# Decoder layer: scores for the softmax maximum from four part products in 64 rows, two heads at once

## The diff under test

The products for the maximum are cut from six to four, so they fit 64 rows (XS). Even heads have them in rows 0 to 63, odd heads in rows 64 to 127; the two remaining products, which the scores for the exponentials still use, lie in the other half, with the rows of the maximum behind them: rows 96 and 97 for even heads, rows 32 and 33 for odd ones, whose rows 34 to 63 are cleared. A unit is now one query tile of an even and an odd head. The matmul for the exponentials takes 98 rows for even heads and 128 for odd heads. Loads go by even and odd heads: eight transfers instead of six for keys, ten instead of three for queries, four instead of two for a maximum. The split maximum is laid out by parity to match. Two more clearings on GpSimd (one of queries' rows behind the first head pair of self-attention, where `normalise(0)` is taken out of the loop) go with it; the semaphore counts follow.

```diff
@@ -30,7 +30,8 @@
 W = 64
 KW = W + P
 XD = D // H
-XS = 6 * XD
+XS = 4 * XD
+XM = (XS + 2 * XD, 2 * XD)
 HG = 4
 NG = H // HG
 NE = 8
...
@@ -337,18 +338,30 @@
                 sp.wait_ge(y_filled, hp * 2 * B)
                 sp.dma_start(wo[:, :], wo_in[hp]).then_inc(wo_loaded, 16)
 
+
+
             def load_keys(b, g):
-                hs = slice(HG * g, HG * (g + 1))
-                for seg, i in enumerate((0, 0, 0, 1, 1, 2)):
-                    src = scr_k[hs, i, :, bass.ds(b * S, S)].rearrange("h d t -> d h t")
-                    sp.dma_start(kp[XD * seg:XD * (seg + 1), hs, :], src).then_inc(split_loaded[g], 16)
+                for r in range(2):
+                    hs = slice(HG * g + r, HG * (g + 1), 2)
+                    src = scr_k.rearrange("h i d t -> (i d) h t")[:, hs, bass.ds(b * S, S)]
+                    for seg in range(2):
+                        row = XS * r + 2 * XD * seg
+                        sp.dma_start(kp[row:row + 2 * XD, hs, :], src[0:2 * XD]).then_inc(split_loaded[g], 16)
+                    for seg in range(2):
+                        row = XS * (1 - r) + XD * seg
+                        sp.dma_start(kp[row:row + XD, hs, :], src[2 * XD * seg:2 * XD * seg + XD]).then_inc(split_loaded[g], 16)
 
             def load_queries(b, g):
-                hs = slice(HG * g, HG * (g + 1))
-                for rows, parts in ((0, 3), (3 * XD, 2), (5 * XD, 1)):
-                    n = XD * parts
-                    src = scr_q.rearrange("h i d t -> (i d) h t")[0:n, hs, bass.ds(b * S, S)]
-                    sp.dma_start(qp[rows:rows + n, hs, :], src).then_inc(split_loaded[g], 16)
+                for r in range(2):
+                    hs = slice(HG * g + r, HG * (g + 1), 2)
+                    src = scr_q.rearrange("h i d t -> (i d) h t")[:, hs, bass.ds(b * S, S)]
+                    row = XS * r
+                    sp.dma_start(qp[row:row + 2 * XD, hs, :], src[0:2 * XD]).then_inc(split_loaded[g], 16)
+                    for seg, i in ((2, 1), (3, 0)):
+                        sp.dma_start(qp[row + XD * seg:row + XD * (seg + 1), hs, :], src[XD * i:XD * (i + 1)]).then_inc(split_loaded[g], 16)
+                    row = XS * (1 - r)
+                    for seg, i in enumerate((2, 0)):
+                        sp.dma_start(qp[row + XD * seg:row + XD * (seg + 1), hs, :], src[XD * i:XD * (i + 1)]).then_inc(split_loaded[g], 16)
 
             sp.wait_ge(zrow_ready, 1)
             sp.dma_start(xsort.rearrange("(j p) d -> p j d", p=P),
...
@@ -380,13 +393,16 @@
 
             def load_max(n, g):
                 sp.wait_ge(m2T_ready, n + 1)
-                for i in range(2):
-                    sp.dma_start(qp[XS + i:XS + i + 1, HG * g:HG * (g + 1), :], xmT[HG * i:HG * (i + 1), :]).then_inc(m_loaded, 16)
+                for r in range(2):
+                    for i in range(2):
+                        k = HG * r + 2 * i
+                        sp.dma_start(qp[XM[r] + i:XM[r] + i + 1, HG * g + r:HG * (g + 1):2, :], xmT[k:k + 2, :]).then_inc(m_loaded, 16)
 
             def load_w13(e, which):
                 dst, src = ((w1s, w1_in), (w3s, w3_in))[which]
                 sp.dma_start(dst[:, bass.ds(e, 1), :].rearrange("p e (c f) -> p (e c) f", c=DC), src[e]).then_inc(w13_loaded, 16)
 
+            sp.wait_ge(rows_cleared, 2)
             load_max(0, 0)
             wait_stored(2 * B * DC)
             with sp.Fori(0, B - 1) as b:
...
@@ -499,6 +518,15 @@
                         cur = pr[:, b % 2, t, :, W:]
                         inv = rinv[:, b % 2, 2 * t:2 * t + 2].unsqueeze(2).to_broadcast([P, 2, KW])
                         nc.gpsimd.tensor_tensor(cur, cur, inv, ALU.mult).then_inc(probs_ready, 1)
+
+            normalise(0)
+
+            pool.wait_ge(ctx_parts_ready, B * DC)
+            pool.wait_ge(probs_ready, QT * B)
+            nc.gpsimd.memset(qp[XM[1]:XS, 1::2, :], 0.0).then_inc(rows_cleared, 1)
+            pool.wait_ge(rows_cleared, 2)
+            with pool.Fori(1, HP) as hp:
+                normalise(hp)
 
 
             for m in range(B * DC):
...
@@ -1169,13 +1198,14 @@
             pair_steps(pe, pair_step, pair_finish)
 
             def cross_scores(n, g, u):
-                h, q2 = u // 2, u % 2
-                hh = HG * g + h
+
+                two, t = u // QT, u % QT
                 if u >= 2 or not isinstance(n, int) or n > 0:
                     pe.wait_ge(nmax_ready, 8 * n + u - 1)
-                for j in range(2):
-                    mm = nc.tensor.matmul(ps[:, 2 * (u % 2) + j, :], qp[0:XS, hh, (2 * q2 + j) * P:(2 * q2 + j + 1) * P],
-                                          kp[0:XS, hh, :], start=True, stop=True)
+                for r in range(2):
+                    hh, rows = HG * g + 2 * two + r, slice(XS * r, XS * (r + 1))
+                    mm = nc.tensor.matmul(ps[:, 2 * (u % 2) + r, :], qp[rows, hh, t * P:(t + 1) * P],
+                                          kp[rows, hh, :], start=True, stop=True)
                 mm.then_inc(xs_filled, 1)
 
             def turn_max(n, par, left=0):
...
@@ -1192,7 +1222,8 @@
                 k, h = u // HG, u % HG
                 if not isinstance(n, int) or n > 0 or u >= 2:
                     pe.wait_ge(ex_ready, 16 * n + u - 1)
-                mm = nc.tensor.matmul(ps[:, 4 + u % 2, :], kp[0:XS + 2, HG * g + h, k * P:(k + 1) * P], qp[0:XS + 2, HG * g + h, :],
+                rows = (XM[0] + 2, P)[h % 2]
+                mm = nc.tensor.matmul(ps[:, 4 + u % 2, :], kp[0:rows, HG * g + h, k * P:(k + 1) * P], qp[0:rows, HG * g + h, :],
                                       start=True, stop=True)
                 mm.then_inc(st_filled, 1)
 
```

More of the change, by code:

```diff
@@ L129, in decoder_layer @@
         xnm = sb("xnm", [P, 2, HG, QT])
-        xm2 = sb("xm2", [P, 2, 2, HG, QT], BF16)
+        xm2 = sb("xm2", [P, 2, 2, 2, HG // 2, QT], BF16)
         xmT = sb("xmT", [2 * HG, S], BF16)
@@ L193, in decoder_layer @@
         mask_zeroed, mask_cut, masks_ready = sem("mask_zeroed"), sem("mask_cut"), sem("masks_ready")
-        cross_zeroed, cross_consts_ready = sem("cross_zeroed"), sem("cross_consts_ready")
+        cross_zeroed, cross_consts_ready, rows_cleared = sem("cross_zeroed"), sem("cross_consts_ready"), sem("rows_cleared")
         before_filled, route_consts_ready, zrow_ready = sem("before_filled"), sem("route_consts_ready"), sem("zrow_ready")
@@ L467, in _ @@
             pool.wait_ge(cross_zeroed, 1)
-            nc.gpsimd.memset(kp[XS:XS + 2, :, :], 1.0).then_inc(cross_consts_ready, 1)
-            pool.wait_ge(cross_consts_ready, 1)
+            nc.gpsimd.memset(kp[XM[0]:XM[0] + 2, 0::2, :], 1.0).then_inc(cross_consts_ready, 1)
+            nc.gpsimd.memset(kp[XM[1]:XS, 1::2, :], 0.0).then_inc(rows_cleared, 1)
+            pool.wait_ge(rows_cleared, 1)
+            nc.gpsimd.memset(kp[XM[1]:XM[1] + 2, 1::2, :], 1.0).then_inc(cross_consts_ready, 1)
+            pool.wait_ge(cross_consts_ready, 2)
             nc.gpsimd.memset(vp[:, :, :, XD:XD + 1], 1.0).then_inc(cross_consts_ready, 1)
@@ L489, in _, with normalise @@
             pool.wait_ge(c_loaded, 16)
-            pool.wait_ge(cross_consts_ready, 2)
+            pool.wait_ge(cross_consts_ready, 3)
             values(0)
-            with pool.Fori(0, HP) as hp:
+            def normalise(hp):
                 for b in range(B):
@@ L617, in copy_mT @@
                 if not isinstance(n, int) or n >= 1:
-                    act.wait_ge(m_loaded, 32 * n)
+                    act.wait_ge(m_loaded, 64 * n)
                 nc.scalar.activation(xmT[:, :], ps[0:2 * HG, 7, 0:S // 2].bitcast(BF16), ACT.Copy).then_inc(m2T_ready, 1)
@@ L821, in cross_max @@
             def cross_max(n, par, u):
-                h, q2 = u // 2, u % 2
+                two, t = u // QT, u % QT
                 dve.wait_ge(xs_filled, 8 * n + u + 1)
-                nc.vector.tensor_reduce(xnm[:, par, h, 2 * q2:2 * q2 + 2], ps[:, 2 * (u % 2):2 * (u % 2) + 2, :], AXX,
+                nc.vector.tensor_reduce(xnm[:, par, 2 * two:2 * two + 2, t], ps[:, 2 * (u % 2):2 * (u % 2) + 2, :], AXX,
                                         ALU.max, negate=True).then_inc(nmax_ready, 1)
@@ L830, in cross_split_max @@
                 dve.wait_ge(nmax_ready, 8 * n + 8)
-                nc.vector.tensor_copy(xm2[:, par, 0, :, :], xnm[:, par, :, :]).then_inc(part1_ready, 1)
+                by_parity = xnm[:, par, :, :].rearrange("p (h r) t -> p r h t", r=2)
+                nc.vector.tensor_copy(xm2[:, par, :, 0, :, :], by_parity).then_inc(part1_ready, 1)
                 dve.wait_ge(part1_ready, n + 1)
-                nc.vector.tensor_tensor(xm2[:, par, 1, :, :], xnm[:, par, :, :], xm2[:, par, 0, :, :],
+                nc.vector.tensor_tensor(xm2[:, par, :, 1, :, :], by_parity, xm2[:, par, :, 0, :, :],
                                         ALU.subtract).then_inc(m2_ready, 1)
@@ L1186, in turn_max @@
                     o = ps[0:2 * HG, 7, t * P // 2:(t + 1) * P // 2].bitcast(BF16)
```

(11 more changed lines are left out.)

## What the kernel has to compute

```python
x = x + self_attention(layernorm(x))
x = x + cross_attention(layernorm(x), ctx, ctx)      # 16 heads, d = 16
x = x + experts(layernorm(x))

def cross_attention(q, k, v):                        # per batch (4) and head (16)
    scores = einsum('bqnd,bknd->bnqk', qh, kh) / sqrt(d)     # 512 x 512
    probs = softmax(scores)
    return einsum('bnqk,bknd->bqnd', probs, vh)
```

## Baseline

| | us |
|---|---|
| median of 3 runs | 1085.73 (1084.18 to 1086.79) |
| span of the profiled execution | 1084.4 |
| PE busy / DVE / ACT / POOL, whole span | 984.7 / 623.5 / 416.2 / 196.9 |
| in the 40 us from 550 to 590 (cross-attention): PE / DVE / ACT | 38.34 / 31.83 / 30.14 |
| matmuls for the maximum, L1177, 256 of them | 85.4 |
| matmuls for the exponentials, L1195, 256 of them | 93.4 |
| matmuls with the values, L1202, 512 of them | 71.0 |
| maxima on VectorE, L824, 128 of them | 151.0 |
| exponentials on ScalarE, L636, 256 of them | 145.0 |

### One profiled run, no edit

The page is one execution under the profiler, slowest core; times in us unless marked ns, Lnnn a source line. Parts: engine busy times, 40 slices in busy tenths (PEclk is TensorE's granted clock), DMA queues, the critical chain, the costliest instruction groups (busy, mean ns, idle before and its releaser), DMA issues.

```text
span 1084.4 us, 16240 instructions
## 1 busy us (share of the span) xinstructions
PE 984.7 (91%) x4958; PEld 602.1 (56%) x4959; DVE 623.5 (57%) x1183; ACT 416.2 (38%) x1085; POOL 196.9 (18%) x244
## 2 busy tenths in 40 slices
PE   3788999999999999669999999789969999999983
PEld 1576777777777777522222222255536565666652
DVE  7677677666667767886777778644212222222224
ACT  1434333444333344525777777732112121222110
POOL 6121222222222222310000000002710000000055
PEclk9999999999999999957999999979989999999997
DMA  9111200000000000051333331314211111111134
GB/s 341 44 53 59 76 9 15 5 15 5 15 5 15 5 15 6 26 149 31 109 103 98 99 98 50 117 48 158 102 54 39 48 39 48 40 47 44 34 104 139
DMA packets 64480, 67.81 MB, mean 63 GB/s; under 512 B 6336, under 2 KB 57792, under 8 KB 64448
## 3 DMA queue, kind: packets, MB, share of 16 engines
q1 hardware_dynamic: 61376, 59.01, 17.3%
q0 software_dynamic: 3072, 8.39, 2.4%
HBM read 44.44 MB, written 22.81 MB: 62 GB/s over the span
## 4 chain that ended last, share of the span: by engine, by line
PE 78%; DVE 9%; POOL 5%; ACT 3%; issue 3%; DMA 1%; POOLq 0%; DVEq 0%; ACTq 0%
PE ps L1362 13%; PE ps L1053 11%; PE ps L1074 7%; PE ps L1376 6%; PE ps L1195 6%; PE ps L1202 6%; PE ps L1061 5%; PE ps L1177 5%; PE ps L1101 5%; PE ps L1092 4%; PE ps L1083 4%; POOL xsort L519 3%; POOL region_a L527 3%; DVE xn L258 2%; PE ps L1368 2%
## 5 line engine op out<-in xcount | busy, mean ns | idle before, releaser
L824 DVE TENSOR_REDUCE xnm<-ps 128x2 f32<-128x1024 f32 x128 | 151.0, 1218 | 39.3 <-PE ps L1177 38.3
L636 ACT ACTIVATE region_b<-ps 128x512 f32<-128x512 f32 x256 | 145.0, 594 | 49.7 <-PE ps L1195 45.5
L501 POOL TENSOR_TENSOR region_a<-region_a,rinv 128x384 f32<-128x384 f32 x128 | 104.0, 833 | 329.2 <-DVE rinv L754 329.2
L1362 PE MATMUL ps<-region_a,xn 128*128 x312 | 145.7, 610 | 0.6 <-ACT xn L682 0.4
L1053 PE MATMUL ps<-xnT,region_a 128*128 128x512 f32 x256 | 124.8, 612 | 0.0
L976 DVE TENSOR_TENSOR region_b<-region_b,ps 128x512 f32<-128x512 f32 x39 | 26.8, 687 | 147.5 <-ACT region_b L686 147.5
L1195 PE MATMUL ps<-region_b 98*128 98x512 bf16 x256 | 93.4, 394 | 13.2 <-ACT region_b L636 11.4
L559 ACT ACTIVATE region_a<-ps,nmax 128x192 f32<-128x192 f32 x256 | 103.4, 438 | 0.0
L566 ACT ACTIVATE region_a<-ps 64x512 f32<-64x512 f32 x32 | 18.9, 590 | 208.0 <-PE ps L1053 208.0
L1074 PE MATMUL ps<-region_a 128*128 128x192 f32 x512 | 93.8, 327 | 1.8 <-ACT region_b L575 1.1
L1362 PEld LDWEIGHTS ps<-region_a,xn 128*128 128x128 f32 x312 | 56.8, 192 | 62.9 <-issue 59.6
(11 more groups left out here) (132 smaller groups left out, 1350.4 us busy)
## 6 DMA issues: line engine op xcount, KB each, us to landing
region_a<-in_L_ffn_w_dram SPq DMA_DIRECT2D x16, 512.0 KB, 3.6
region_b<-scr_k SPq DMA_DIRECT2D x96, 64.0 KB, 2.2
xsort<-zrow SPq DMA_DIRECT2D x1, 4992.0 KB, 23.3
xn<-xsort SPq DMA_DIRECT2D x39, 128.0 KB, 2.0
ysort<-xn SPq DMA_DIRECT2D x39, 128.0 KB, 1.7
region_b<-in_L_ffn_w_dram SPq DMA_DIRECT2D x8, 512.0 KB, 7.9
region_a<-in_L_attn_w_qkv_dram SPq DMA_DIRECT2D x16, 192.0 KB, 2.8
scr_k<-region_b SPq DMA_DIRECT2D x24, 128.0 KB
```

The source lines that it names most:

```text
L501: nc.gpsimd.tensor_tensor(cur, cur, inv, ALU.mult).then_inc(probs_ready, 1)
L636: nc.scalar.activation(ex[:, k % 2, h, :], ps[:, 4 + u % 2, :], ACT.Exp).then_inc(ex_ready, 1)
L824: nc.vector.tensor_reduce(xnm[:, par, h, 2 * q2:2 * q2 + 2], ps[:, 2 * (u % 2):2 * (u % 2) + 2, :], AXX, ALU.max, negate=True).then_inc(nm ...
L1362: mm = nc.tensor.matmul(ps[:, bank, :], xgT[:, par, c, :], we[:, c, :], start=(c == 0), stop=(c == DC - 1))
```

## Measured

New time over old: 1.005, so close to no change.

The kernel after takes 1090.68 us, median of four runs (1090.07 to 1091.37), against 1085.62 (1084.18 to 1086.79): 1.005 of the time before, 95% interval 1.0038 to 1.0062. It is slower by some 5 us.

What follows compares the result with a forecast made beforehand. The prediction took TensorE, tightly coupled to ScalarE's exponentials, to bound cross-attention; +4 us from units, +2 from transfers and +2 from the start gave likeliest 1093 us, range 1074 to 1107.

Steps and rivals of the forecast that it cites:

- The unit: Cross-attention's scores for the maximum: row halves together save 0.21 us per unit, two shape changes cost about 0.1 each.
- The second weight load: In each unit for the maximum, the second half's weight load adds 0 to 0.1 us, +4 us in all.
- The maximum's transfers in each group: In cross-attention's groups, four row stores take 2.5 us to issue instead of 1.24; 0 to 0.5 us a group, +2 us.
- The queue at the start: At cross-attention's start, 40 query loads instead of 12 queue 13 us more before the first maximum; mostly slack, +2 us.
- The extra clearing on GpSimd is off the path: The added clearing of rows on GpSimd was taken to be off the path, with no time put on it.

## Looking back

### Why the prediction was right in its sum and wrong in its parts

The forecast was slower, likeliest 1093 us, between 1074 and 1107; it is 1090.7. The kernel lost its 5 us ahead of cross-attention's groups, at two places: the first maximum came late through the one issuing queue, and VectorE's first normalisation was held by GpSimd's clearings. The first made TensorE wait 4.34 us, the second made the normalisation 2.57 us longer. The matmuls for the maximum gained a little, 1.3 us before the first exponentials and 0.13 us in each group. With ten query loads put behind the first maximum alone, the kernel took 1085.6 us, level with before (1086.9 in the same set of runs); with one clearing taken out of the start alone, 1088.0; with both, 1082.5.

- **The unit: price equal to saving.** The step was that the two row halves run together and save 0.21 us, and that two changes of the array's shape, 0.1 us each by the hand-overs at the value block, eat that. That held: from one exponentials' matmul over a unit to the next it was 0.66 us before and is 0.64 after, and it was 0.86 us when half the rows were used without running two at once, with 1099 us for the whole kernel. The Trainium skill, TensorEngine Tiling (Array Packing), Key Properties, says that changing the tiling mode drains the engine. This case agrees in what it shows, a later hand-over at each change, 0.32 us instead of 0.22 at a granted clock of 1.00; the drain itself no run here shows.
- **The second weight load: wrong.** The forecast put it on top, 0 to 0.1 us a unit, +4 us. There was none: a unit hands over after 0.32 us, as a single 98-row matmul does at such a change. The forecast also took the value matmuls for the only ones that changed the shape before. The four transposes of the maxima did so too, and the unit ahead of them, which adds only one change, gains: 1.18 us for that stretch instead of 1.30. That is most of the gain of a group. The unit behind the value block saves 0.1 us as well, but the transposes after it wait for ScalarE's copy and start 1.78 us behind the value block either way. The term was -0.13 us a group, 13.46 to 13.33, or about -2 us instead of +4.
- **The maximum's transfers in each group: too pessimistic.** Four issues take 2.42 us as foreseen, but the next group's first matmul wasn't held; it came 1.00 us after the value block as ever. +2 us were forecast, 0 measured.
- **The queue at the start: right mechanism, undersized.** Forecast were 13 us more of issuing, nearly all of it slack, and +2 us. The 40 loads end at 485.8 us, the stores 8.05 us later, and the first maximum, ready at about 486.1, is issued at 493.96; TensorE waits 4.34 us. It shows as a loss of 3.1 us between the first unit and the first exponentials, since the units there ran 1.3 us faster than before. With the ten loads moved behind the first maximum, the first exponentials' matmul started 4.4 us earlier, and the median was 5.1 us lower. The slack was assumed, not counted along the queue.
- **"The extra clearing on GpSimd is off the path": wrong, and the one step that was put at nothing.** Nothing waits for the clearing by a semaphore, but VectorE's normalisation of 0.41 us an operation took 3.6 us for each of three while three clearings of 3.5 us ran, 2.57 us more than before. Taking one clearing out of the start shortened the normalisation by 3.56 us and brought the first transposes from 19.98 to 16.52 us. The Trainium skill, SBUF — State Buffer, Who interferes with whom, has the rule: VectorE's operations in a two-port mode and GpSimd's share a port pair that is held for a whole instruction, and the other blocks. The trace agrees in what it shows, one VectorE operation held per clearing; the port itself no run here shows. The row of the kernel before (8.84 us for four operations of 0.41) had shown it already.

So the total came near by luck, because errors cancelled: +8 us forecast from units (+4), transfers (+2) and start (+2), against some -2 from the groups, +5.3 up to the first exponentials and +0.8 behind group 14 in the traces.

### What to carry to other kernels

Count what a packing costs at its borders: two matmuls on row halves save one streaming time (about 0.21 us here), and two changes of the array's shape cost 0.20. So packing paid only where units of that shape stood together (19.8 us instead of 21.1 ahead of the first exponentials) or next to another change (0.12 us at the turned maxima), and even there only if what follows doesn't wait for something else, as behind the values. When a layout multiplies transfers, follow the single queue in order up to the first small transfer that an engine waits for; moving ten loads behind it was worth as much as the whole loss. And an engine without waiters isn't off the path if it can hold another: look for operations that last as long as another engine's operation beside them.

### What the runs showed that was not expected

- A clearing's time went by elements along a row, not by the number of rows: 2 x 8192 took 6.92 us, 32 x 4096 and 2 x 4096 both about 3.5 us. So clearing 32 rows was no dearer than clearing 2, and three calls instead of one made 10.6 us of 6.9.
- An issue mostly took 0.39 to 0.47 us whether it loaded 32 or 64 KB: 40 loads took 19.7 us where 12 larger ones with the same bytes took 5.64.
- In the last two groups no units are left. In the first of them TensorE waits 2.8 us for ScalarE in both kernels, and then the granted clock falls: it was 0.72 from 697 to 703 us before, and 0.60 from 700 to 707 us after. The interval from the transposes of group 14 to those of group 15 grew by 0.7 us (702.85 - 686.30 = 16.55 to 706.63 - 689.38 = 17.25), and from there to those of group 16 it shrank by 0.4 (23.50 to 23.06). No experiment was made on it.
